# A gated delta-rule layer with MLP: solve coefficients and gram blocks fetched through memory, level 64 on all quadrants

## The edit

From the second build on, each 16x16 gram block is stored to memory (`diag`, 8 transfers) and read back repeated over its 16 partitions (`coef`, 8 transfers); -beta is stored once in 32 small transfers and read by 8 transfers a step (`nbeta`). VectorE then works out the key factors in five small operations (`key_factors`), placed after eight of the remaining nine query taps, and the last tap stands between the two query silus. The cross blocks of the gram matrix (`gx`) come by 2 transfers a step in place of two GpSimd copies. Broadcast products, coefficient copies, the masking on VectorE and the spreading on GpSimd remain for the first build alone. At level 64 the transposes, products and joins are spread over both partition halves and both banks. The eps operation moves from VectorE to ScalarE, the query taps of different tiles are interleaved, and GpSimd's row mask moves ahead of its HT product.

```diff
+KV_TAPS = [("k", 1), ("v", 1), ("k", 2), ("v", 2), ("k", 3), ("v", 3)]
+FIRST_TAPS = KV_TAPS + [(tile, i) for tile in ("q0", "q1", "q2", "q3") for i in (1, 2, 3)]
+LATER_TAPS = KV_TAPS + [("q0", 1), ("q0", 2), ("q0", 3), ("q1", 1), ("q1", 2), ("q2", 1), ("q1", 3), ("q2", 2), ("q3", 1),
+                        ("q2", 3), ("q3", 2), ("q3", 3)]
...
 
                 if chain is not None and build is not None:
                     load_rows(build)
+                    load_beta(build)
+                if build is not None:
+                    cross_gram(build)
...
+            def load_beta(step):
+
+                if step == 1:
+                    sp.wait_ge(beta_stored, 16 * NC * B * HKV)
+                else:
+                    nb_done.wait(sp, step - 1, 1)
+                for n in range(NB):
+                    own = slice(n * BLK, (n + 1) * BLK)
+                    rows = beta_rows[chunk(step), group(step), n].unsqueeze(0).broadcast_to([BLK, B, GRP * BLK])
+                    sp.dma_start(nbeta[own].rearrange("p b h t -> p b (h t)"), rows).then_inc(ld_nbeta, 16)
+
+            def cross_gram(step):
+
+
+                g = gram[step % 2]
+                gram_kept.wait(sp, step, 1)
+                if step:
+                    for n in range(NB):
+                        own = slice(n * BLK, (n + 1) * BLK)
+                        sp.dma_start(diag[step % 2, n].rearrange("b (t s) -> t b s", t=BLK), g[own, :, own]).then_inc(diag_stored, 16)
+                    sub_done.wait(sp, step - 1, 6)
+                    kk_chain.wait(sp, step - 1, 4)
+                    sp.wait_ge(diag_stored, 16 * NB * step)
+                    for n in range(NB):
+                        blocks = diag[step % 2, n].unsqueeze(0).broadcast_to([BLK, B, BLK * BLK])
+                        sp.dma_start(coef[n * BLK:(n + 1) * BLK, :, 0:BLK * BLK], blocks).then_inc(ld_coef, 16)
+                gh_ready.wait(sp, step - 2, 6)
+                sp.dma_start(gx[step % 2][sides[0], :, 0:HALF], g[sides[1], :, sides[1]]).then_inc(ld_gx, 16)
+                sp.dma_start(gx[step % 2][sides[1]], g[sides[0]]).then_inc(ld_gx, 16)
...
             load_rows(0)
+            sp.wait_ge(su["brow_kept"], 1)
+            for c in range(NC):
+                for b in range(B):
+                    for j in range(HKV):
+                        r0 = ((c * B + b) * HKV + j) * GRP
+                        sp.dma_start(beta_rows[c, j, :, b].rearrange("n (h t) -> h n t", h=GRP),
+                                     brow[r0:r0 + GRP].rearrange("p (n t) -> p n t", t=BLK)).then_inc(beta_stored, 16)
...
                         if lv == 2:
-                            for h in range(GRP):
-                                c0 = (b * GRP + h) * HALF
-                                last = pe.transpose(bankY[0][0:HALF, c0:c0 + HALF], HF[0:HALF, b, h], ident[0:HALF, 0:HALF])
+                            for h in range(GRP // 2):
+                                c0 = (b * GRP // 2 + h) * HALF
+                                two = HF[0:HALF, b, 2 * h:2 * h + 2].rearrange("p h t -> p (h t)")
+                                last = pe.transpose(bankY[0][:, c0:c0 + HALF], two, ident[0:HALF, 0:HALF])
                             continue
...
                         if lv == 2:
-                            n = GRP * HALF
-                            mm(bankY[1 - b][HALF:, 0:n], lhsT=g[0:HALF, b, HALF:], rhs=Hn[0:HALF, b * n:(b + 1) * n],
-                               start=True, stop=True).then_inc(gh_ready.sem, 1)
+                            for i, side in enumerate(sides):
+                                gk = g[side, b, HALF:] if i == 0 else gx[chain % 2][side, b, HALF:]
+                                last = mm(bankY[1 - i][HALF:, b * P:(b + 1) * P], lhsT=gk, rhs=Hn[side, b * P:(b + 1) * P],
+                                          start=True, stop=True)
+                                if b == B - 1:
+                                    last.then_inc(gh_ready.sem, 1)
...
-                                last = mm(bankH[b][0:HALF, h * HALF:(h + 1) * HALF], lhsT=W2[HALF:, b, h], rhs=HF[HALF:, b, h],
+                                c0 = (b * GRP + h) // 2 * HALF
+                                last = mm(bankH[h % 2][sides[h % 2], c0:c0 + HALF], lhsT=W2[HALF:, b, h], rhs=HF[HALF:, b, h],
                                           start=True, stop=True)
...
-                if run and build is not None:
-                    for b in range(B):
-                        broadcast_rows(b)
...
+                    qss_done.wait(act, chain, 2)
+                    var_done.wait(act, last_step, 1)
+                    fn(eps8[:], qss[:].rearrange("p b h -> p (b h)"), ACT.Copy, scale=4 * EPS_O * D, bias=EPS_K * 4 * EPS_O * D)\
+                        .then_inc(eps_done.sem, 1)
...
-                    for b in range(B):
-                        keep_coef(build, b)
...
+                def taps(n):
+
+
+                    order = LATER_TAPS if run else FIRST_TAPS
+                    sums = [tap for tap in order if tap[1] < TAPS - 1]
+                    for _ in range(n):
+                        tile, i = order[taken[0]]
+                        taken[0] += 1
+                        m = CH.index(tile)
+                        view = conv_bank(tile, build)[:, 0:B * XW].rearrange("p (b t) -> p b t", b=B)
+                        if i == 1:
+                            tap0_done.wait(dve, build, m + 1)
+                        else:
+                            tap_sum.wait(dve, build, sums.index((tile, i - 1)) + 1)
+                        done = tap_sum if i < TAPS - 1 else taps_done
+                        stt(out=conv[:, m], in0=view[:, :, HALO - i:XW - i],
+                            scalar=w_conv[:, bj * TILES + m, TAPS - 1 - i:TAPS - i], in1=conv[:, m],
+                            op0=ALU.mult, op1=ALU.add).then_inc(done.sem, 1)
...
+                def key_factors():
+
+
+                    dve.wait_ge(ld_coef, 16 * NB * build)
+                    ts(kkr[:, 0], coef[:, :, 0:BLK * BLK:BLK + 1], EPS_K, None, ALU.add).then_inc(kk_chain.sem, 1)
+                    kk_chain.wait(dve, build, 1)
+                    nc.vector.reciprocal(kkr[:, 1], kkr[:, 0]).then_inc(kk_chain.sem, 1)
+                    tt(out=kkr[:, 2], in0=kkr[:, 0], in1=sel.unsqueeze(1).broadcast_to([P, B, BLK]), op=ALU.mult)\
+                        .then_inc(kk_chain.sem, 1)
+                    dve.wait_ge(ld_nbeta, 16 * NB * build)
+                    sub_done.wait(dve, build - 1, 6)
+                    kk_chain.wait(dve, build, 2)
+                    tt(out=coef[:, :, BLK * BLK:].rearrange("p b (h t) -> p b h t", h=GRP), in0=nbeta[:],
+                       in1=kkr[:, 1].unsqueeze(2).broadcast_to([P, B, GRP, BLK]), op=ALU.mult).then_inc(nb_done.sem, 1)
+                    kk_chain.wait(dve, build, 3)
+                    nc.vector.tensor_reduce(kk[:, 1], kkr[:, 2], AX.X, ALU.add).then_inc(kk_chain.sem, 1)
...
                     silu(kvT[bp_][:], 0, 2, 1)
                 if run and build is not None:
-                    taps("q0")
+                    taps(1)
                 if finish and chain >= 2:
                     add_heads(chain - 2)
+                if run and build is not None:
+                    taps(1)
                 if finish:
                     add_eps(last_step)
-                if build is not None:
+                if run and build is not None:
+                    taps(1)
+                if chain is None:
                     G = fill[FILL.index("G") % 3]
-                    if chain is None:
...
+                if build is not None:
+                    taps(8 if run else 9)
                     if chain is None:
                         log_decays()
                     if build + 1 < NC:
                         split_x(build + 1)
                 if run and build is not None:
+                    key_factors()
                     silu(qT[bp_][:, 0:2], 2, 2, 2)
+                    taps(1)
                     silu(qT[bp_][:, 2:4], 4, 2, 3)
                 if run:
...
-                    qss_done.wait(dve, chain, 2)
-                    var_done.wait(dve, last_step, 1)
-                    ts(eps8[:], qss[:].rearrange("p b h -> p (b h)"), EPS_K, 4 * EPS_O * D, ALU.add, ALU.mult).then_inc(eps_done.sem, 1)
-                    for b in range(B):
-
-                        ht_joined.wait(dve, chain, 4 + b + 1)
-                        ttf_done.wait(dve, chain, b + 1)
-                        tt(out=HT[0:HALF, b, :, HALF:], in0=bankH[b][0:HALF, 0:GRP * HALF].rearrange("p (h m) -> p h m", h=GRP),
-                           in1=DT[p][0:HALF, b, :, HALF:], op=ALU.mult).then_inc(tts_done.sem, 1)
+                    ht_joined.wait(dve, chain, 6)
+                    ttf_done.wait(dve, chain, 2)
+                    for i, side in enumerate(sides):
+                        heads = slice(i, B * GRP, 2)
```

(143 more changed lines are left out.)

32 lines of the change are left out of this document (7 added, 25 removed).

## The program it belongs to

```python
qkv = _causal_dwconv_silu(x @ qkv_w.T, conv_w)      # 4 taps per channel
q, k, v = jnp.split(qkv, [H * DK, H * DK + HKV * DK], axis=-1)
q = _l2norm(q) * DK ** (-0.5); k = _l2norm(k)       # k, v shared by 4 query heads
alpha = jnp.exp(jax.nn.log_sigmoid(x @ gk_w.T) / 16.0)
beta = jax.nn.sigmoid(x @ b_w.T)
def step(Sstate, inp):
    q_t, k_t, v_t, a_t, b_t = inp
    Sstate = Sstate * a_t[..., None, None]
    v_pred = jnp.einsum('bhk,bhkv->bhv', k_t, Sstate)
    delta = (v_t - v_pred) * b_t[..., None]
    Sstate = Sstate + jnp.einsum('bhk,bhv->bhkv', k_t, delta)
    o_t = jnp.einsum('bhk,bhkv->bhv', q_t, Sstate)
    return (Sstate, o_t)
o = o * jax.lax.rsqrt(jnp.mean(o * o, axis=-1, keepdims=True) + EPS) * out_norm_w
attn = (o * jax.nn.silu(x @ g_w.T)).reshape(B, S, H * DV) @ o_w.T
x = _layernorm(x + attn)
x = _layernorm(x + (silu(x @ w_gate.T) * (x @ w_up.T)) @ w_down.T)
```

## The kernel as it stood

| | |
|---|---|
| time, median of 3 | 656.79 us |
| profiled execution | 654.17 us, span 652.4 us |
| busy share PE / DVE / ACT / POOL | 91% / 85% / 68% / 49% |
| chain that ended last, by engine | PE 67%, DVE 14%, issue 7%, ACT 7%, POOL 3% |
| broadcast_rows, PE L621 | x64, 22.6 us in all |
| coef copies, ACT L887 | x32, 436 ns each |
| convolution taps, DVE L1239 | x288, 478 ns each |

### Its profile

One profiled execution on the slowest core, in us unless ns is written; L12 is line 12 of the kernel. 1 busy time (PEld: TensorE's weight loads), 2 busy tenths in 40 slices (PEclk: granted clock), 3 DMA queues, 4 the chain that ended last, 5 costly groups with the idle time before them and its releaser, 6 DMA issues.

```text
span 652.4 us, 15567 instructions
## 1 busy us (share of the span) xinstructions
PE 595.6 (91%) x5073; PEld 490.3 (75%) x5073; DVE 551.9 (85%) x2056; ACT 442.6 (68%) x1510; POOL 322.7 (49%) x408
## 2 busy tenths in 40 slices
PE   6667899999989999999899999998999886999996
PEld 6555768776968787769687868696878663999995
DVE  2988989999999999999999999999999975555554
ACT  3434759796867697868676978686779695462331
POOL 2536282846472728374727293737272822143332
PEclk9668999999999999999999999999999997999999
DMA  7250100030111010201110101010000220000000
GB/s 241 101 98 5 62 1 34 2 82 1 35 34 35 32 33 3 80 4 33 34 47 20 34 3 34 1 34 9 26 8 29 92 103 0 2 1 2 17 18 33
DMA packets 11951, 23.85 MB, mean 37 GB/s; under 512 B 2144, under 2 KB 5600, under 8 KB 11488
## 3 DMA queue, kind: packets, MB, share of 16 engines
q1 hardware_dynamic: 11872, 22.87, 12.1%
HBM read 21.75 MB, written 1.11 MB: 35 GB/s over the span
## 4 chain that ended last, share of the span: by engine, by line
PE 67%; DVE 14%; issue 7%; ACT 7%; POOL 3%; DMA 0%; SPq 0%; POOLq 0%; DVEq 0%; ACTq 0%
PE bank L491 8%; PE bank L726 6%; PE bank L510 6%; PE bank L808 6%; PE bank L712 5%; PE bank L740 4%; DVE conv L1239 3%; PE bank L824 3%; PE bank L733 3%; ACT bank L997 2%; PE bank L621 2%; PE bank L689 2%; PE bank L702 2%; PE bank L592 2%; PE bank L612 2%
## 5 line engine op out<-in xcount | busy, mean ns | idle before, releaser
L1239 DVE SCALAR_TENSOR_TENSOR conv<-bank,w_conv,conv 128x256 f32<-128x256 f32 x288 | 128.7, 478 | 10.6 <-ACT conv L868 5.3
L1656 POOL TENSOR_TENSOR HF<-zsub,cst 128x256 f32<-128x256 f32 x32 | 22.5, 723 | 142.2 <-DVE zsub L1281 142.2
L1277 DVE TENSOR_TENSOR zprod<-sub,zsub 128x20 f32<-128x20 f32 (+15 forms) x512 | 81.2, 199 | 0.0
L1281 DVE TENSOR_REDUCE zsub<-zprod 128x4 f32<-128x20 f32 (+15 forms) x512 | 75.3, 188 | 0.0
L491 PE MATMUL bank<-xb_hi,w_hi 128*128 128x262 f32 x192 | 64.4, 336 | 6.2 <-ACT bank L997 4.6
L868 ACT ACTIVATE conv<-bank,w_conv 128x256 f32<-128x256 f32 x96 | 43.7, 469 | 29.0 <-PE bank L491 21.5
L510 PE MATMUL bank<-wo,OT 128*128 128x256 f32 x256 | 61.6, 385 | 0.0
L1552 POOL TENSOR_TENSOR rms<-ssum,pw 128x8 f32<-128x8 f32 x16 | 26.2, 1636 | 69.8 <-DVE ssum L1215 69.8
L491 PE MATMUL bank<-xb_lo,w_hi 128*128 128x262 f32 x192 | 56.4, 294 | 0.0
L491 PE MATMUL bank<-xb_hi,w_lo 128*128 128x262 f32 x192 | 56.0, 292 | 0.0
L1590 POOL TENSOR_TENSOR sub<-coef 128x256 f32<-128x256 f32 (+1 forms) x64 | 55.6, 888 | 0.0
(11 more groups left out here) (178 smaller groups left out, 1893.3 us busy)
## 6 DMA issues: line engine op xcount, KB each, us to landing
DT<-cum_rows SPq DMA_DIRECT2D x16, 512.0 KB, 4.9
w_raw<-wqkvT SPq DMA_DIRECT2D x3, 768.0 KB, 7.4
wg_raw<-wgT SPq DMA_DIRECT2D x4, 512.0 KB, 5.6
wo<-owT SPq DMA_DIRECT2D x4, 512.0 KB, 5.0
x_res<-xtok SPq DMA_DIRECT2D x2, 512.0 KB, 6.1
ff_all<-wgateT SPq DMA_DIRECT2D x1, 1024.0 KB, 4.7
ff_all<-wupT SPq DMA_DIRECT2D x1, 1024.0 KB, 8.3
ff_all<-wdownT SPq DMA_DIRECT2D x1, 1024.0 KB, 10.2
```

The source lines that it names most:

```text
L1239: stt(out=conv[:, m], in0=view[:, :, HALO - i:XW - i], scalar=w_conv[:, bj * TILES + m, TAPS - 1 - i:TAPS - i], in1=conv[:, m], op0=ALU.mu ...
L1277: tt(out=zprod[:, b, :, 0:t + 1], in0=sub[:, b, :, t, 0:t + 1], in1=zsub[:, b, :, 0:t + 1], op=ALU.mult).then_inc(z_prod.sem, 1)
L1281: nc.vector.tensor_reduce(zsub[:, b, :, t + 1], zprod[:, b, :, 0:t + 1], AX.X, ALU.add)\
```

## Expected

With VectorE and TensorE nearly full, the path through a step was taken to bound the kernel: 40 to 55 us lost over 14 steps, 8 to 12 at the start, 7 given back, hence 706 us, range 660 to 735.

## Timing with the edit

New time over old: 1.1328, so slower.

The changed kernel takes 743.17 us (742.73 to 747.09) against 656.88 us: the ratio is 1.1328, 95% interval 1.1285 to 1.1372. It is slower, 86.3 us more, and above the forecast range.

What follows compares the result with a forecast made beforehand.

Steps and rivals of the forecast that it cites:

- a slow trip: Behind the gram copy, two dependent rounds of eight transfers take about 10 us; PT starts about 14 us after it, not 9.3.
- small gains elsewhere: In each step, eps off VectorE saves 0.6 to 0.8 us; interleaved taps and level 64 save perhaps 0.5 us.
- a slow start: At the start, 32 beta stores, 14 us, precede the row load that GpSimd's mask awaits: 8 to 12 us lost once.
- the 4.3 us behind the transfers: On VectorE before PT, the factors and two silus with a tap and a tanh between them take some 4.3 us.
- The strongest way to a faster kernel: Short-row issues cost only 0.1 us, both rounds under 5 us; each step gains 1 us, 638 us; chance of faster 0.20.
- The 1.6 us: On the path from gram copy to PT, removing TensorE's coefficient broadcast and its copies takes away about 1.6 us.

## Afterwards

### Why the prediction was right in its direction and wrong in its size

The main cause of the slowdown is the trip of the gram blocks through memory. Eight stores and eight dependent loads are issued one by one by SyncE, about 0.46 us apart, and in the step shown the trip took 10.6 us from the end of the gram copy to the first key factor, in the path of each of 15 steps. With one store and one load in place of eight and eight the kernel took 692.1 us in place of 743.2. With the last query tap also moved ahead of the key factors it took 666.0 us. The kernel before took 656.9 us beside the changed kernel and 652.7 to 653.5 us beside the runs told here, so that each gain from 743.2 us holds 3 to 5 us of that difference.

The prediction added up a slow trip, small gains elsewhere and a slow start to 49 us; measured were 86.3 us. The trip was right. What failed is the sum behind it: gains of 15 to 18 us were subtracted that did not come, and the slower clock of TensorE, 17.8 us, was left out.

- The trip was forecast at about 10 us, and PT, VectorE's product of the query-key scores with the decay, at 14 us after the gram copy; measured were 10.6 and 14.4 us, against 9.3 before. This step held. The forecast took 0.45 us for every issue whatever its size, though its rows have issues of 0.34 to 0.68 us; for the transfers of 2 and 32 KB it was close. The issues, not the landings, are most of the trip: a series of eight issues took 3.6 to 5.0 us, while in the step shown the last store landed 1.71 us and the last load 1.82 us after its issue began. In the Trainium skill, DMA: Bandwidth & Descriptors, section "Issuing engines are not separate DMA queues", the time to initiate a DMA is called usually small relative to the DMA itself. For one transfer these rows show 0.42 us of issuing against 1.4 to 1.8 us to the landing; in a series of eight the issuing adds up to 3.6 us and is the longer part.
- The forecast subtracted 0.6 to 0.8 us a step for moving the eps operation off VectorE, and 0.5 us a step for the interleaved taps and the new level 64. This step failed. Together these were 15 to 18 us of gain over 14 steps. With level 64, eps and the interleaving alone, and the last query tap early, the kernel took 650.4 us against 653.5, a gain of 3 us. Before PT 5.7 us were gained over 15 steps, and behind PT, where eps had stood, 4.8 us were lost, so that the steps themselves gained 0.9 us. There TensorE was busy for all of the 19 us from 354 to 373 us in the kernel before, so the trace suggests that it sets the pace and that a VectorE operation taken away there shortens nothing.
- That TensorE's clock would fall was left out of the sum, and this step failed too. TensorE idles 4.5 us ahead of its KS products (keys times state), after which its granted clock is 0.50, that is 1.2 of 2.4 GHz, and the KS products had a median of 1061 ns in place of 592. From PT to the next gram copy the steps became 17.8 us longer in all. Five useless products put into the wait held the clock at 1.00 there, took these 17.8 us away, and made the kernel 19.4 us faster, 723.7 us. In the Trainium skill, TensorE: Matmul & The Clock Gate, section "HAM oscillation — how this bites in real kernels", waits for DMA between short bursts of products let the clock fall again each time; this trace agrees, with 0.89 over the steps, and 0.98 with the fill.
- The last query tap, held back between the two silus, was in the forecast path as a part of the 4.3 us behind the transfers (measured: 3.8 us), but not seen as a cost of its own. A tap of 0.5 us and the tanh behind it cost 19.3 us in the changed kernel (723.9 us with the tap early) and 25.4 us without any new transfer (675.9 against 650.4 us). It also holds the bank that the first KS product needs.
- The start was forecast to lose 8 to 12 us to the 32 stores of beta. They took 11.1 us on SyncE's queue and made the first gram block's store start 2.7 us after its gram copy, but the first PT of a full step came only 1.7 us later, at 61.27 against 59.58 us, since the gram copy ahead of it came 3.3 us earlier. This term was sized too large.
- The strongest way to a faster kernel was said to be a trip short enough to hide, which takes the coefficient broadcast out of the path and gives 638 us. With a trip of one store and one load, which hides, the kernel still took 692.1 us. That price left out what the factors and the tap add in the path. It also counted on a broadcast that was not there: in the kernel before, VectorE reached PT with no wait on the coefficients, as the prediction itself says. The 1.6 us that it gave for the broadcast and its copies do not follow from the table either, whose rows make 1.4 and 0.9 us a step; the forecast of 706 us does not use them.

Forecast were 3 to 4 us a step in 14 steps and some 10 at the start. Measured were 71.7 us between gram copy and PT (4.8 us a step) and 17.8 us behind it. The losses do not simply add: a shorter wait for the transfers is also a shorter idle time of TensorE, so that of the 51 us gained with one store and one load 7.7 us lie behind PT.

Some 13 us remain with one block and the early tap (666.0 against 653.5 us), and 15.6 us against the kernel that has level 64, eps and the early tap but none of the new transfers (650.4 us). Between gram copy and PT these two differ by 16.7 us in 15 steps, 1.1 us a step, and the five key factors take 1.0 us on VectorE behind the taps in each step. So the factors are the likely rest; no run took them out alone, and the nbeta and gx transfers and GpSimd's earlier row mask weren't tried apart either.

### What to carry to other kernels

Count the issues of a series of small transfers, not their bytes: two dependent rounds of eight cost 10.6 us here, where one and one hid behind other work. Place an operation by who waits behind it: a tap of 0.5 us between two silus cost 15 to 25 us over 15 steps here; ahead of them, in the time in which VectorE waited for the transfers anyway, it added nothing to that path. When a new wait stops TensorE, add what its lower clock costs afterwards, and do not count an engine's saving where another engine is busy without a gap: eps, moved off VectorE beside a full TensorE, shortened nothing here.

### What the runs showed of the hardware

- A store of 2 KB and a load of 32 KB hold SyncE's queue equally long, 0.42 us in the median with 0.04 us between two of them; from issue to landing they take 1.4 and 1.8 us in the median. The two gx transfers in the same queue, 32 and 64 KB, held it for 0.6 us each in the step shown.
- Useless products were worth doing: with 4.56 us of them in each step's wait the kernel took 723.7 us against 743.2 us, that is 2.6% less, and 2.1% less by the ratios to the kernel before (1.1094 against 1.1328).
